# Two bias constants of a four-layer graph network formed apart, with new engine orders

## The chip, the cores and the metric

The kernel runs on the 8 cores of one Trainium2 chip. Each core works on 4 of the 32 graphs, and the cores don't exchange anything. The time is device microseconds of the slowest core; the median of several executions counts.

## What is computed

For each graph x is 256 x 256 (nodes by features) and adj is 256 x 256. Four layers follow one another, each with a residual and a layer norm. Only the first two matter here:

```
# layer 0
query, keyt, value = x Wq' + bq, x Wk' + bk, x Wv' + bv
weight = adj * exp(query keyt');  weight = weight / sum(weight, axis=2)
x = layernorm(x + weight value)
# layer 1
Xw = x Wv + bv;  sj, si = Xw aw[:d], Xw aw[d:]
T = adj * exp(leaky_relu(sj + si' + ab));  T = T / sum(T)
x = layernorm(x + relu(x Wk0 + bk0 + T x Wk1 + bk1 + T T x Wk2 + bk2))
# layer 2: hypergraph convolution, relu, layer norm, hypergraph convolution
# layer 3: x W3a + (adj x / deg) W3b, relu
```

Two scalars of the biases are formed on the chip: bq.bk, which goes into the exponent of layer 0, and (aw_j + aw_i).bv + ab, which goes into the exponent of layer 1.

## The kernel before

Each tensor of a graph is a [128, 2, 256] tile. Products are made in three terms: each factor is split into a high part (rounded by ACT, the functions ending in `_hi`) and a low part (the rest, made by DVE or POOL, ending in `_lo`), and TensorE adds high x high, high x low and low x high in PSUM. The four graphs are interleaved. What each engine does in which order is written out by hand in four strings, PE_ORDER, ACT_ORDER, DVE_ORDER and POOL_ORDER; `walk` calls the named step for the graphs behind the colon. Engines wait for one another only by semaphores, and each engine works strictly in its order: whatever stands behind a waiting step waits too. SyncE issues all DMAs on one queue, in the order weights of layer 0, xT, cols, adjT, biases, x, further weights, adj.

The steps of the first 35 us, for graph g: `xT_hi`, `xT_lo` split the input. `fold_score` multiplies Wk and Wq, `fold_biases` makes the column Wq bk, `fill` is idle work that keeps TensorE going. `t:g` multiplies by the folded weights, `v:g` makes the values, `sT:g` the scores, `eT:g` (ACT) their exponential with the bias c_col, `pT:g` (POOL) times adj, `pT_hi`, `pT_lo` its split, `pv:g` the weighted sum, `z0:g`, `stats0:g`, `norm0:g` the layer norm. `HT:g` and `binv:g` (DVE), `HTb:g` (ACT) and `gram:g` (TensorE) make layer 2's incidence matrix ahead of time. `xb:g` (POOL) adds the value bias to x. `fold_layer1` (TensorE) and `layer1_folded` (DVE) make the columns of layer 1.

The two scalars: DVE's `bias_product` (L657, L659) puts the parts of bq.bk into dots[:, 0], `layer1_aw` (L691, L693, L695) those of the other into dots[:, 1], from the tile cols, which comes by DMA. TensorE's `fold_consts` (L1057) sums both over the partitions with a matrix of ones; it stands between v:1 and sT:0. DVE's `consts` (L685, L686) copies them to e_const and bqbk and so raises qk_cols to 2, which ACT's `v_hi` (L480) and TensorE's v:2 wait for. DVE's order has `layer1_aw` ahead of t_lo:0, the low part for sT:0. TensorE's t:1, t:2 and t:3 wait until v_lo of the graphs 0 to 1, 0 to 2 and all is done (L768).

Of the kernel before, what the change touches and what calls it, by code (L numbers as in the profile page):

```python
# [32 lines left out]
DMA = 16  # L33
# [14 lines left out]
    adj_sum:1 G_hi:1 pT_hi:3 zs:0 y2_hi:0 x1:1 G_hi:2 e1:0 HTb:3 drow:1 y1:0 T_hi:0 x1T_hi:1 drow:2 x1:2 adj_sum:2  # L48
    x1T_hi:2 G_hi:3 w1_hi:0 x1:3 drow:3 zs:1 y2_hi:1 e1:1 zs:2 y2_hi:2 x1T_hi:3 e1:2 adj_sum:3 T_hi:1 y1:1 T_hi:2
    layer3_hi:0 y1:2 layer2_w2_hi:0 x2:0 w1_hi:1 x2_hi:0 zs:3 y2_hi:3 e1:3 w1_hi:2 T_hi:3 y1:3 x2:1 x2_hi:1 arow:2  # L50
    u_hi:0 w1_hi:3 u_hi:1 r:0 x2:2 arow:3 x2_hi:2 sq:0 r_hi:0 x2:3 u_hi:2 r:1 aT_hi:0 x2_hi:3 sq:1 r_hi:1 r:2 u_hi:3
# [9 lines left out]
    w1:2 y2_lo:3 h1:1 stats1:1 x2b:0 u:0 y0:3 h1:2 w1:3 u:1 stats1:2 x2b:1 h1:3 stats1:3 sqs:0 u:2 r_lo:0 x2b:23
    hstat:0 sqs:1 u:3 r_lo:1 yf:0 hstat:1 sqs:2 yf:1 r_lo:2 z3:0 stats3:0 r_lo:3 sqs:3 hstat:2 yf:2 hstat:3 x3T_lo:0
    z3:1 stats3:1 yf:3 z3:2 stats3:2 yb_lo:0 z3:3 stats3:3 x3T_lo:1 z4:0 x3T_lo:2 yb_lo:12 x3T_lo:3 z4:1 yb_lo:3
    z4:23 z4_end:0 outp:3
# [1362 lines left out]
```

## Time and profile before

| what | us |
|---|---|
| median of 3 runs (135.48 to 138.39) | 135.79 |
| the profiled execution | 136.68 |
| its span, slowest core | 133.9 |
| its other cores | 132.4 to 133.8 |
| TensorE busy | 125.4 (94%) |
| VectorE (DVE) busy | 109.8 (82%) |
| POOL busy | 95.5 (71%) |
| ScalarE (ACT) busy | 94.1 (70%) |

Times in the profile count from the first instruction of a core. Each engine is shown with its busy intervals; the time before an instruction in which its engine had nothing to do is put down to what released it.

### The profile page before, as it was taken

The numbers are of one execution on the slowest core, as the hardware profiler recorded it, in microseconds if no ns is written. First come the engines' busy times: TensorE is split into PE (matmuls) and PEld (weight loads), VectorE is DVE, ScalarE is ACT, GpSimd is POOL, SyncE is SP. The second block draws the span as 40 slices with busy tenths as digits, with TensorE's granted clock in tenths as the row PEclk, the third lists the DMA queues.
The fourth block names the chain that finished last, engine by engine and source line by source line (L and its number), as shares of the span: only waits on it lengthen the run. The fifth ranks groups of instructions, "written<-read, shape, count | busy, mean of one in ns | idle before, by whom it ended". The sixth has DMA issues, their size and how long they took to land.

```text
span 133.8 us, 2827 instructions; the slowest of 8 cores (132.4 to 133.9 us)
## 1 busy us (share of the span) xinstructions
PE 125.4 (94%) x964; PEld 120.8 (90%) x964; DVE 109.8 (82%) x357; ACT 94.1 (70%) x200; POOL 95.5 (71%) x121
## 2 busy tenths in 40 slices
...
GB/s 124 196 295 302 347 288 366 312 96 0 5 2 0 157 5 0 0 2 0 5 0 0 0 0 5 0 2 0 0 5 0 0 2 5 0 0 0 78 78 157
DMA packets 5341, 9.49 MB, mean 71 GB/s; under 512 B 720, under 2 KB 2128, under 8 KB 5328
## 3 DMA queue, kind: packets, MB, share of 16 engines
...
q14 instruction: 6, 0.05, 0.1%
...
## 4 chain that ended last, share of the span: by engine, by line
PE 73%; DVE 13%; DMA 5%; issue 3%; SPq 2%; POOL 2%; POOLq 0%; DVEq 0%
PE ps L1013 30%; PE ps L1020 17%; PE ps L1001 13%; DMA cols<-in_cols 5%; PE ps L1316 3%; PE ps L1177 3%; SPq L241 1%; PE ps L1165 1%; PE ps L1170 1%; DVE sm L754 1%; POOL edge L316 1%; DVE dots L693 1%; SPq L244 1%; DVE sm L764 1%; DVE dots L695 1%
## 5 line engine op out<-in xcount | busy, mean ns | idle before, releaser
L322 POOL TENSOR_TENSOR sm<-sm,minus_half 128x2 f32<-128x2 f32 (+1 forms) x16 | 12.7, 794 | 8.0 <-DVE sm L765 7.6
L316 POOL TENSOR_TENSOR feat<-rest,feat 128x512 fp32r<-128x512 f32 x12 | 15.9, 1332 | 1.8 <-ACT feat L438 1.7
L438 ACT ACTIVATE feat<-rest 128x512 fp32r<-128x512 f32 x12 | 7.4, 628 | 5.6 <-DVE rest L922 4.3
L1001 PE MATMUL ps<-wk_hi,feat 128*128 128x512 f32 x32 | 10.6, 398 | 0.0
L316 POOL TENSOR_TENSOR feat<-wide,feat 128x512 fp32r<-128x512 f32 x4 | 5.1, 1282 | 7.0 <-ACT feat L438 7.0
L768 DVE TENSOR_TENSOR val<-ps,val 128x512 fp32r<-128x512 f32 x12 | 8.2, 684 | 2.0 <-ACT val L438 1.8
L361 POOL TENSOR_TENSOR bufa<-bufa,adjT 128x512 f32<-128x512 f32 x4 | 5.2, 1295 | 6.0 <-ACT bufa L494 6.0
L1013 PE MATMUL ps<-feat,edge 128*128 128x256 f32 x64 | 9.4, 289 | 0.0
L1013 PE MATMUL ps<-val,edge 128*128 128x258 f32 x64 | 9.3, 287 | 0.0
L438 ACT ACTIVATE val<-ps 128x512 fp32r<-128x512 f32 x12 | 7.2, 604 | 2.5 <-PE ps L1020 2.5
L1013 PEld LDWEIGHTS ps<-val,edge 128*128 128x128 f32 x64 | 8.2, 189 | 0.1
L1013 PEld LDWEIGHTS ps<-feat,edge 128*128 128x128 f32 x64 | 8.2, 189 | 0.1
L1013 PE MATMUL ps<-w_hi,edge 128*128 128x258 f32 x32 | 8.1, 291 | 0.0
L586 ACT ACTIVATE wide<-ps,cols 128x256 f32<-128x256 f32 x16 | 6.3, 472 | 2.5 <-PE ps L1020 2.5
L369 POOL TENSOR_TENSOR wide<-wide,adjT 128x512 f32<-128x512 f32 x4 | 5.2, 1291 | 3.9 <-ACT wide L556 3.9
L1013 PE MATMUL ps<-w_lo,edge 128*128 128x258 f32 x32 | 7.9, 282 | 0.0
L1013 PE MATMUL ps<-feat,w_hi 128*128 128x256 f32 x32 | 7.8, 284 | 0.0
L316 POOL TENSOR_TENSOR edge<-adjT,edge 128x512 fp32r<-128x512 f32 x4 | 5.6, 1409 | 2.8 <-ACT edge L438 2.8
L1013 PE MATMUL ps<-feat,w_lo 128*128 128x256 f32 x32 | 7.6, 278 | 0.0
L438 ACT ACTIVATE edge<-wide 128x512 fp32r<-128x512 f32 (+1 forms) x8 | 6.7, 842 | 0.9 <-POOL wide L369 0.9
L1001 PEld LDWEIGHTS ps<-wk_hi,feat 128*128 128x128 f32 x32 | 6.0, 189 | 1.5
L438 ACT ACTIVATE feat<-wide 128x512 fp32r<-128x512 f32 x4 | 2.4, 629 | 6.1 <-DMA wide<-in_xT 6.1
...
## 6 DMA issues: line engine op xcount, KB each, us to landing
wide<-in_xT SPq DMA_DIRECT2D x4, 256.0 KB, 7.2
adjT<-in_adjT SPq DMA_DIRECT2D x4, 256.0 KB, 7.6
wide<-in_x SPq DMA_DIRECT2D x4, 256.0 KB, 10.0
wide<-in_adj SPq DMA_DIRECT2D x4, 256.0 KB, 12.2
...
```

Source lines behind the costliest of these rows:

```text
L316: pool.tensor_tensor(lo, full, hi.bitcast(F32), ALU.subtract).then_inc(s[done], 1)
L322: pool.tensor_tensor(rstd[g][:, ts], veps[g][:, ts], minus_half[:, ts], ALU.pow).then_inc(s["rs"], 1)
L361: pool.tensor_tensor(E0[g], E0[g], adjT[g][:, :, :], ALU.mult).then_inc(s["pT"], 1)
L369: pool.tensor_tensor(E1[g], E1[g], adjT[g][:, :, :], ALU.mult).then_inc(s["T"], 1)
L438: act.activation(hi, full, ACT.Copy).then_inc(s[done], 1)
L586: last = act.activation(R2[g][:, k, :], hidden(g, k), ACT.Relu, bias=b1_col[:, k:k + 1])
L768: dve.tensor_tensor(lo, full, hi.bitcast(F32), ALU.subtract).then_inc(s[done], 1)
L1001: last = pe.matmul(out, lhs(k, a), rhs(k, b), start=(k == 0 and m == 0), stop=(k == kt - 1 and m == 2))
L1013: pe.matmul(out, lhs(i, k, a), rhs(i, k, b), start=(i % per_bank == 0 and k == 0 and m == 0), stop=False)
L1020: last = pe.matmul(out, lhs(i, k, a), rhs(i, k, b), start=False, stop=((i + 1) % per_bank == 0 and k == kt - 1))
L1177: last = pe.transpose(bank(g, 0)[:, d, tl(j)], X[:, j, tl(d)], ident[:, :])
L1316: last = pe.matmul(out, feat[g][:, a, k, tl(j)], w3[b][:, k, :], start=(n == 0 and k == 0 and m == 0), stop=(alone and n == len(outs) - 1 ...
```

## The change

bq.bk is now summed in fold_biases, behind the columns of Wq bk, and copied by score_cols, so qk_cols rises once, to 1. The scalar of layer 1 is summed in fold_layer1, into a free column of another bank (mm_e), and copied by layer1_folded. fold_consts and consts are gone. The four orders are laid anew; of them the diff below shows the first lines, up to some 35 us, and the lines on yb, x3T and aN.

```diff
 PE_ORDER = """
-    warm_up:0 fold_score:0 fold_biases:0 fill:0 t:0 v:01 fold_consts:0 sT:0 v:23 t:12 pv:0 sT:1 t:3 gram:0
-    fold_layer1:0 sT:2 pv:1 drow:0 sT:3 gram:1 x1T:0 pv:2 y2:0 siT:0 gram:2 drow:1 pv:3 y10:0 drow:2 x1T:1 gram:3
+    warm_up:0 fold_score:0 fill:0 fold_biases:0 t:0 v:01 sT:0 v:2 t:1 v:3 t:2 pv:0 sT:1 t:3 gram:0 sT:2
+    fold_layer1:0 pv:1 drow:0 sT:3 x1T:0 gram:1 pv:2 y2:0 siT:0 gram:2 pv:3 drow:1 y10:0 drow:2 x1T:1 gram:3 z1:0
...
-    ag:0 x3T:2 yb:1 ya:1 x3T:3 yb:2 ag:1 ya:2 yb:3 ag:2 ya:3 ag:3 ag_end:0
+    ag:0 x3T:2 yb:1 ya:1 yb:2 x3T:3 ag:1 ya:2 yb:3 ag:2 ya:3 ag:3 ag_end:0
 ACT_ORDER = """
-    xT_hi:0 score_hi:0 value_hi:0 xT_hi:1 t_hi:0 xT_hi:23 v_hi:01 eT:0 HTb:0 v_hi:23 pT_hi:0 t_hi:1 HTb:1 t_hi:2
-    layer1_hi:0 eT:1 HTb:2 pT_hi:1 G_hi:0 t_hi:3 eT:2 adj_sum:0 x1:0 drow:0 pT_hi:2 layer2_w1_hi:0 eT:3 x1T_hi:0
+    xT_hi:0 score_hi:0 value_hi:0 xT_hi:12 t_hi:0 xT_hi:3 v_hi:01 HTb:0 eT:0 v_hi:2 t_hi:1 pT_hi:0 HTb:1 v_hi:3
+    t_hi:2 layer1_hi:0 eT:1 HTb:2 G_hi:0 pT_hi:1 t_hi:3 eT:2 x1:0 adj_sum:0 drow:0 pT_hi:2 adj_sum:1 x1T_hi:0 eT:3
...
 DVE_ORDER = """
-    start:0 score_col:0 score_cols:0 score_lo:0 bias_product:0 value_lo:0 layer1_aw:0 t_lo:0 consts:0 HT:0 binv:0
-    v_lo:0 HT:1 v_lo:1 HT:2 v_lo:2 binv:1 v_lo:3 HT:3 t_lo:1 z0:0 layer1_bias:0 binv:2 t_lo:2 stats0:0 layer1_lo:0
-    layer1_folded:0 dinv:0 G_lo:0 t_lo:3 z0:1 stats0:1 binv:3 adeg:0 x1T_lo:0 z0:2 scol:0 G_lo:1 dinv:1 adeg:1
+    start:0 bias_product:0 score_col:0 score_lo:0 value_lo:0 score_cols:0 t_lo:0 HT:0 v_lo:0 binv:0 v_lo:1 HT:1
+    binv:1 HT:2 v_lo:2 layer1_aw:0 HT:3 t_lo:1 layer1_bias:0 v_lo:3 z0:0 binv:2 t_lo:2 stats0:0 layer1_lo:0 G_lo:0
+    dinv:0 layer1_folded:0 t_lo:3 z0:1 stats0:1 binv:3 adeg:0 x1T_lo:0 z0:2 scol:0 G_lo:1 dinv:1 adeg:1 y2_lo:0
...
 POOL_ORDER = """
-    xT_lo:0123 pT:0 xb:0 pT_lo:0 xb:1 pT:1 norm0:0 pT_lo:1 pT:2 xb:2 pT_lo:2 norm0:1 pT:3 xb:3 pT_lo:3
+    xT_lo:0123 xb:0 pT:0 pT_lo:0 xb:1 pT:1 norm0:0 pT_lo:1 pT:2 xb:2 pT_lo:2 norm0:1 pT:3 xb:3 pT_lo:3
...
-    norm2:3 yf_lo:2 norm3:1 yf_lo:3 norm3:2 aT_lo:1 norm3:3 aT_lo:2 norm4:0 aT_lo:3 norm4:123 norm4_end:0
+    norm3:1 yf_lo:3 norm3:2 aT_lo:1 norm3:3 aN:3 aT_lo:2 norm4:0 aT_lo:3 norm4:123 norm4_end:0
...
-        mm_qk_col, mm_consts = ps[2][:, 1, 0:2], ps[2][:, 1, 2:4]
+        mm_qk_col, mm_bqbk = ps[2][:, 1, 0:2], ps[2][:, 1, 2:3]
+        mm_e = ps[3][:, 1, 304 + 2 * DT:305 + 2 * DT]
...
             def v_hi_(g):
                 act.wait_ge(s["v_ps"], g + 1)
-                act.wait_ge(w["qk_cols"], 2)
+                act.wait_ge(w["qk_cols"], 1)
...
             def score_cols(_):
                 dve.wait_ge(w["score_bias"], 1)
-                dve.tensor_copy(qk_col[:, :], mm_qk_col).then_inc(w["qk_cols"], 1)
-
-            def consts(_):
-                dve.wait_ge(w["score_bias"], 2)
-                dve.wait_ge(w["ld_cols"], DMA)
-                dve.tensor_tensor(e_const[:, :], mm_consts[:, 1:2], ab_col, ALU.add)
-                dve.tensor_copy(bqbk[:, :], mm_consts[:, 0:1]).then_inc(w["qk_cols"], 1)
+                dve.tensor_copy(qk_col[:, :], mm_qk_col)
+                dve.tensor_copy(bqbk[:, :], mm_bqbk).then_inc(w["qk_cols"], 1)
...
             def layer1_folded(_):
                 dve.wait_ge(w["layer1"], 1)
+                dve.wait_ge(w["ld_cols"], DMA)
+                dve.tensor_tensor(e_const[:, :], mm_e, ab_col, ALU.add)
...
+                pe.wait_ge(w["dots"], 1)
+                pe.matmul(mm_bqbk, ones[:, :], dots[:, 0:1], start=True, stop=True).then_inc(w["score_bias"], 1)
-
-            def fold_consts(_):
-
-                pe.wait_ge(w["dots"], 2)
-                pe.matmul(mm_consts, ones[:, :], dots[:, 0:2], start=True, stop=True).then_inc(w["score_bias"], 1)
 
             def fold_layer1(_):
...
                 pe.wait_ge(s["v_lo"], G)
+                pe.wait_ge(w["dots"], 2)
+                pe.matmul(mm_e, ones[:, :], dots[:, 1:2], start=True, stop=True)
...
                 if g == G - 2:
-                    pe.wait_ge(w["qk_cols"], 2)
+                    pe.wait_ge(w["qk_cols"], 1)
```

## Rows read from the trace of the kernel before

**Rows 1.** Spans of the cores and their mean granted TensorE clock.

```profile
core 0: 133.9 us, clock 0.991
...
core 6: 133.4 us, clock 0.996
core 7: 133.8 us, clock 0.991
```

**Rows 2.** Core 0, busy us (count) of PE, PEld, DVE, ACT, POOL by stretch.

```profile
60.00:80.00 20.00, 20.00 (x158) 19.36 (x157) 16.53 (x44) 12.91 (x25) 17.95 (x16) 1.00 0.01 1
```

**Rows 3.** Core 0, timeline of TensorE: start, us, line; in brackets idle before.

```profile
12.58 0.65 PE L1020 MATMUL ps<-v_hi,feat 128*128 128x258 f32 x4
14.41 0.38 PE L1057 MATMUL ps<-dots,ones 128*128 128x2 f32 x2 [1.19 <-DVE dots L695]
14.66 1.20 PE L1013 MATMUL ps<-feat,edge 128*128 128x256 f32 x8
...
22.10 1.12 PE L1013 MATMUL ps<-val,edge 128*128 128x258 f32 x8
...
31.44 0.74 PE L1020 MATMUL ps<-val,edge 128*128 128x258 f32 x4 [0.63 <-POOL edge L316]
```

**Rows 4.** Timeline of TensorE, fold_consts on core 6 and on core 7.

```profile
13.65 0.28 PE L1057 MATMUL ps<-dots,ones 128*128 128x2 f32 x2
...
14.31 0.39 PE L1057 MATMUL ps<-dots,ones 128*128 128x2 f32 x2 [1.15 <-DVE dots L695]
```

**Rows 5.** Core 0, timeline of VectorE.

```profile
11.94 1.20 DVE L693 TENSOR_TENSOR dots<-cols 128x2 f32<-128x2 f32 x1
13.18 1.18 DVE L695 TENSOR_TENSOR dots<-dots 128x1 f32<-128x1 f32 x1
14.28 0.86 DVE L777 SCALAR_TENSOR_TENSOR edge<-ps,qk_col,edge 128x256 fp32r<-128x256 f32 x2
...
15.20 0.40 DVE L799 TENSOR_SCALAR_CACHE_REDUCE GB<-adjT 128x256 fp32r<-128x256 f32 x1
...
15.98 0.17 DVE L805 TENSOR_SCALAR sm<-sm 128x2 f32<-128x2 f32 x1
...
16.67 0.68 DVE L768 TENSOR_TENSOR val<-ps,val 128x512 fp32r<-128x512 f32 x1
...
24.74 0.42 DVE L699 TENSOR_TENSOR bk_bc<-bufb 128x256 f32<-128x256 f32 x1
25.19 0.43 DVE L701 TENSOR_TENSOR bk_bc<-bk_bc,bufb 128x256 f32<-128x256 f32 x1
...
34.40 0.76 DVE L764 TENSOR_SCALAR sm<-sm 128x2 f32<-128x2 f32 x1
```

**Rows 6.** Core 0, timeline of POOL: xT_lo, pT:0 and pT_lo:1.

```profile
10.58 3.77 POOL L316 TENSOR_TENSOR feat<-wide,feat 128x512 fp32r<-128x512 f32 x3 [1.88 <-ACT feat L438]
17.57 1.30 POOL L361 TENSOR_TENSOR bufa<-bufa,adjT 128x512 f32<-128x512 f32 x1 [3.22 <-ACT bufa L494]
...
30.10 1.28 POOL L316 TENSOR_TENSOR edge<-bufa,edge 128x512 fp32r<-128x512 f32 x1
```

**Rows 7.** Core 0, timeline of ScalarE: v_hi:0, eT:0 and half of HTb:0.

```profile
15.37 0.26 ACT L480 ACTIVATE sm<-ps,bqbk 128x2 f32<-128x2 f32 x1 [3.10 <-DVE bqbk L686]
...
16.63 0.86 ACT L494 ACTIVATE bufa<-ps,sm 128x256 f32<-128x256 f32 x2
17.34 0.94 ACT L508 ACTIVATE work<-GB,sm 128x256 fp32r<-128x256 f32 x2
```

**Rows 8.** Core 0, two DMAs: issue on SyncE, then KB and us to landing.

```profile
4.48 2.13 SPq L241 DMA_DIRECT2D adjT<-in_adjT  x3
...
7.41 0.71 SPq L241 DMA_DIRECT2D wide<-in_x  x1
...
adjT<-in_adjT SPq DMA_DIRECT2D x1, 256.0 KB, 8.6
...
wide<-in_x SPq DMA_DIRECT2D x1, 256.0 KB, 9.1
```

More of the change, by code:

```diff
@@ L44 @@
+    fold_layer1:0 pv:1 drow:0 sT:3 x1T:0 gram:1 pv:2 y2:0 siT:0 gram:2 pv:3 drow:1 y10:0 drow:2 x1T:1 gram:3 z1:0
+    x1T:2 y2:12 siT:1 drow:3 z2:0 siT:2 x1T:3 spread_layer2:0 y10:12 z1:1 y2:3 z1:2 siT:3 z2:1 uT:0 y10:3 z2:2
+    arow:2 z1:3 uT:1 h:0 z2:3 h:1 arow:3 uT:2 y:0 h:2 uT:3 y:1 h:3 u2:0 y:23 x3T:0 u2:1 yb:0 u2:2 ya:0 u2:3 x3T:1
+    ag:0 x3T:2 yb:1 ya:1 yb:2 x3T:3 ag:1 ya:2 yb:3 ag:2 ya:3 ag:3 ag_end:0
 """
 ACT_ORDER = """
-    xT_hi:0 score_hi:0 value_hi:0 xT_hi:1 t_hi:0 xT_hi:23 v_hi:01 eT:0 HTb:0 v_hi:23 pT_hi:0 t_hi:1 HTb:1 t_hi:2
@@ L47 @@
-    layer1_hi:0 eT:1 HTb:2 pT_hi:1 G_hi:0 t_hi:3 eT:2 adj_sum:0 x1:0 drow:0 pT_hi:2 layer2_w1_hi:0 eT:3 x1T_hi:0
[L48 to L51, printed above, removed]
@@ L52 @@
-    yf_hi:0 sq:2 r_hi:2 r:3 yf_hi:1 r_hi:3 sq:3 x3:0 x3T_hi:0 yf_hi:23 yb_hi:0 x3:1 aT_hi:1 x3:2 x3T_hi:1 own:0 x3:3
-    x3T_hi:2 aT_hi:2 yb_hi:12 aT_hi:3 x3T_hi:3 own:1 outp:0 yb_hi:3 outp:123
+    xT_hi:0 score_hi:0 value_hi:0 xT_hi:12 t_hi:0 xT_hi:3 v_hi:01 HTb:0 eT:0 v_hi:2 t_hi:1 pT_hi:0 HTb:1 v_hi:3
+    t_hi:2 layer1_hi:0 eT:1 HTb:2 G_hi:0 pT_hi:1 t_hi:3 eT:2 x1:0 adj_sum:0 drow:0 pT_hi:2 adj_sum:1 x1T_hi:0 eT:3
+    G_hi:1 layer2_w1_hi:0 pT_hi:3 x1:1 zs:0 y2_hi:0 e1:0 G_hi:2 drow:1 HTb:3 adj_sum:2 y1:0 T_hi:0 x1T_hi:1 drow:2
@@ new lines @@
+    x1:2 x1T_hi:2 G_hi:3 w1_hi:0 x1:3 drow:3 zs:1 y2_hi:1 e1:1 zs:2 y2_hi:2 adj_sum:3 e1:2 T_hi:1 layer3_hi:0 y1:1
+    x1T_hi:3 T_hi:2 x2:0 y1:2 w1_hi:1 x2_hi:0 zs:3 y2_hi:3 w1_hi:2 e1:3 layer2_w2_hi:0 T_hi:3 y1:3 x2:1 x2_hi:1
+    u_hi:0 w1_hi:3 u_hi:1 r:0 x2:2 x2_hi:2 sq:0 r_hi:0 r:1 r_hi:1 u_hi:2 arow:2 x2:3 x2_hi:3 sq:1 r:2 sq:2 aT_hi:0
+    arow:3 u_hi:3 r_hi:2 yf_hi:0 r:3 sq:3 r_hi:3 yf_hi:1 x3:0 x3T_hi:0 yf_hi:23 x3:1 yb_hi:0 aT_hi:1 x3:2 x3T_hi:1
+    own:0 aT_hi:2 x3T_hi:2 yb_hi:1 x3:3 yb_hi:2 x3T_hi:3 aT_hi:3 own:1 yb_hi:3 outp:0123
@@ L61 @@
[L61 to L64, printed above, removed]
+    start:0 bias_product:0 score_col:0 score_lo:0 value_lo:0 score_cols:0 t_lo:0 HT:0 v_lo:0 binv:0 v_lo:1 HT:1
+    binv:1 HT:2 v_lo:2 layer1_aw:0 HT:3 t_lo:1 layer1_bias:0 v_lo:3 z0:0 binv:2 t_lo:2 stats0:0 layer1_lo:0 G_lo:0
```

23 lines of the change are left out of this document (12 added, 11 removed).

## The prediction

> **What bounds the kernel now.** I read the spans of the cores first, then how busy each engine is by stretch, then who TensorE waits for, then the order of time on each engine up to 35 us. Cores 0 and 7 end last, at 133.9 and 133.8 us; core 6 follows at 133.4 [rows 1]. In the middle TensorE never pauses: it is busy for all of 60 to 80 us [rows 2]. So what is saved early arrives at the end only if it makes TensorE's own queue shorter or removes a pause from it. On core 0 the pauses that matter are two. At 14.41 the small product L1057 (fold_consts) had waited 1.19 us for DVE's L695, and at 31.44 the low terms of pv:1 had waited 0.63 us for POOL's pT_lo:1 [rows 3]. Core 7 has the first pause too, 1.15 us; on core 6 the same product starts at 13.65 with no wait [rows 4]. Its row stands for six of the eight cores: the wait that the change is about is a matter of two cores, and these are the two that set the time.
>
> Why those two: L693 and L695 are sums over two numbers and last 1.20 and 1.18 us, where a neighbour of that size, L805, lasts 0.17 [rows 5]. POOL runs three 1.26 us instructions without a gap from 10.58, which end at 11.84, 13.09 and 14.35 [rows 6]; L693 ends at 13.14 and L695 at 14.36, each just behind one of them. L764, a tensor_scalar, is held in the same way, 0.76 [rows 5]. So a small DVE instruction on SBUF data waits out the POOL instruction that it meets. The Trainium skill (SBUF — State Buffer, section "Who interferes with whom") tells this as an exclusive lock on ports that VectorE and GpSimd share, taken by VectorE instructions with two SBUF inputs and by copy, cast and tensor_scalar in their two-port form, the later one waiting for the whole of the earlier; the three rows agree.
>
> **The sum is made against the profiled execution:** span 133.9, time 136.68, so 2.8 us lie around the span. The median of the runs shown, 135.79, is 0.9 below it; I carry the difference in span over to the median.
>
> **The constants.** On core 0 TensorE was done with v:1 at 14.41 - 1.19 = 13.22. The pair of records of L1057 cost 14.66 - 14.41 = 0.25 [rows 3]. After the change one such pair (bq.bk) stands in fold_biases, ahead of t:0, and another (e_const) in fold_layer1. A pair can't cost less than nothing, and 0.25 is the nearest row; I take 0.25 each. So sT:0 can start at 13.22 + 0.25 = 13.47 in place of 14.66, and the second pair gives back 0.25: net 14.66 - 13.47 - 0.25 = 0.94 us saved on cores 0 and 7, and 0.25 lost on the six others (one pair goes, two come).
>
> Is sT:0 ready then? It needs t_hi:0 and t_lo:0. ACT had been idle for 3.10 us before 15.37, so all copies ahead of v_hi:0, t_hi:0 among them, were over by 12.27 [rows 7]; moving xT_hi:2 ahead of t_hi:0 can't make it later than that. t_lo:0 (0.86) stood at 14.28 only because L695 was ahead of it [rows 5]. Now it ends by 12.27 + 0.86 = 13.13. The extra copy of bq.bk on DVE and the addition in layer1_folded are small instructions on PSUM, hidden under TensorE's queue; uncovered they would cost about 0.15 each (estimate from L805).
>
> **HTb:0 ahead of eT:0, xb:0 ahead of pT:0.** adjT of graph 0 is issued at 4.48 and lands 8.6 later, at 13.08 [rows 8]. On DVE HT:0 then takes 15.98 - 15.20 = 0.78, v_lo:0 0.68 and binv:0 16.67 - 15.98 = 0.69 [rows 5]: 13.13 + 0.78 + 0.68 + 0.69 = 15.28. HTb:0 is two pairs of at most 0.94 [rows 7], say 1.7, so eT:0 starts at 17.0, where it was at 16.63. This eats nearly the whole lead of the exponentials. xb:0 needs x of graph 0, issued at 7.41 and landing 9.1 later, at 16.51 [rows 8]; with 1.30 like pT:0 [rows 6] it ends at 17.81, and eT:0 (0.86) at 17.86: the two meet, so it costs nothing.
>
> What is late next is pv:0. Between sT:0 (14.66) and pv:0 (22.10) TensorE runs five products of twelve matmuls, 7.44 us or 1.49 each [rows 3]. The new order has the same five, so pv:0 is due at 13.47 + 7.44 = 20.91. pT:0 ends at 17.86 + 1.30 = 19.16; a copy of about 0.6 on ACT and pT_lo:0, 1.28, bring the low part to about 21.1, and it is wanted about 1.0 after 20.91. It just fits, and the 0.94 survives if DVE keeps up (first rival).
>
> **layer1_bias ahead of z0:0.** L699 and L701 stood between z0:0 and stats0:0, 0.42 + 0.43 = 0.85 us [rows 5]. stats0:0 feeds norm0:0 on POOL, which stands ahead of pT_lo:1 (30.10), for which pv:1 waited 0.63 [rows 3, 6]. Taking 0.85 out of that chain removes the 0.63, if DVE isn't later at z0:0. The bounds are nothing and 0.63; I take 0.63, as 0.85 is more. fold_layer1 now follows sT:2, just ahead of pv:1: the same products, no cost.
>
> **The rest of the orders.** Past 45 us the swaps are of neighbours that were ready (arow, x2b, r_lo, yb:2 before x3T:3), and aN:3 moves late on POOL. They lie under a TensorE that is busy throughout [rows 2], so I put them at nothing. Uncovered, one POOL or DVE instruction is late by up to 1.3 us (the 1.30 of rows 6).
>
> **Sum.** Core 0: 133.9 - 0.94 - 0.63 = 132.3; core 7: about 132.3. Core 6: 133.4 + 0.25 - 0.63 = 133.0, and it is now the slowest. 133.9 - 133.0 = 0.9, so the time is 135.79 - 0.9 = 134.9. The likeliest case's own range is 134.5 to 135.4: one pair cheaper, or half of the 0.63 left.
>
> **Rivals.**
> (a) Slower: the collision moves to binv:1. Its place is DVE between HT:1 and HT:2. By the walk above DVE reaches binv:1 at 15.28 + 0.68 + 0.78 = 16.74 on core 0, and xb:0, now first on POOL, starts at 16.51 and is followed at once by pT:0. If its first small instruction waits for 17.81 and the next for 19.1, the rest follow by 19.6; then HT:2 and v_lo:2 end at 19.6 + 0.78 + 0.68 = 21.1. t:2 waits for v_lo:2 and is due at 20.91 - 1.49 = 19.42: 1.7 us of new pause, more than the 1.19 gained, and everything on DVE behind it, layer1_aw, t_lo:1, layer1_bias, z0:0, stats0:0, comes that much later and meets xb:1 and pT:1 in turn. Price on core 0: 1.7 - 1.19 + 0.25 = 0.8, less 0.63 where the pause before pv:1 goes all the same, up to 0.6 more where it grows: 135.79 + 0.2 to + 1.4, or 136.0 to 137.2. It decides as soon as x lands before DVE has begun binv:1 and eT:0 is ready when xb:0 ends. For it: the held rows 5, and both times on core 0. Against: where x lands earlier there is a gap between xb:0 and pT:0 into which the 0.69 of binv:1 fits. Chance 0.22.
> The Trainium skill (same section) speaks for this rival: by it a second VectorE instruction of that kind must wait again for each GpSimd instruction that it finds running, which gives the 136.0 to 137.2 and not 134.9; whether they meet is what no row of the kernel before shows.
> (b) No change, 135.4 to 136.0: cores 0 and 7 fall by 0.94, but stats0:0 comes no earlier, the 0.63 stays, and core 6 with its 0.25 is slowest: 133.65, a time of 135.5. For it: eT:0 at 17.0 is no earlier than before. Chance 0.20.
> (c) More: every core loses the 0.63 and core 6 the 0.25 cost as well, with a small pause elsewhere closed: 133.8 to 134.5. Chance 0.10.
>
> **How the numbers follow.** The forecast 134.9 has 0.44, (a) 0.22, (b) 0.20, (c) 0.10. The remaining 0.04 is a new pause past 45 us. The range takes in the upper half of (c) and most of (a): 134.1 to 136.9. A change of 2% is 2.7 us, about what a measurement of this kernel can tell from no change. All pauses of core 0 named here come to 1.8, so faster by 2% has 0.02. Slower by 2% needs (a) on top of its price, or a new pause of its own: 0.05. Within 2%: 0.93.
>
> **What would show it.** Right: L1057's successor causes no pause, sT:0 starts near 13.5 on a core with an early start, the wait for pT_lo:1 is gone, and core 0 and core 7 end with the others. Wrong by (a): small instructions of binv:1 lasting near 1.2 us, and t:2 (L1001 on qk) waiting for v_lo:2. Wrong by (b): the 0.63 before pv:1's low terms as before. Wrong altogether: a pause of TensorE between 45 and 126 us.

## The result and the profile after

The changed kernel takes 137.7 us (median; 136.82 to 137.98) against 135.7 for the kernel before on the same chip: a ratio of 1.014, with an interval of 1.008 to 1.020. It is slower by some 1.4%, where 134.9 was forecast; whether by as much as 2%, the interval leaves open. The profiled execution took 136.82, its span is 135.0. (Ratios and their 95% intervals, here and below, leave out executions that lie over 1.5% above the fastest of their kernel.)

The spans of the cores and their granted clock come first, as in [rows 1]:

```profile
core 0: 134.0 us, clock 0.991
core 1: 131.9 us, clock 0.997
core 2: 135.0 us, clock 0.992
core 3: 135.0 us, clock 0.991
core 4: 132.2 us, clock 0.991
core 5: 132.0 us, clock 0.990
core 6: 131.3 us, clock 0.997
core 7: 134.2 us, clock 0.991
```

The cores have fallen into two kinds. Cores 1, 4, 5 and 6 (the early cores below) end at 131.3 to 132.2, earlier than any core in the profile of before; cores 0, 2, 3 and 7 (the late cores) end at 134.0 to 135.0, and one of them sets the time. Which cores are late changes from execution to execution: in the three other executions the slowest was core 6, core 2 and core 1. So the change did bring what was hoped for, on half of the cores here, and something else on the others. Core 1 and core 2 are compared below.

TensorE on core 1 (start, us, line; in brackets idle before): sT:0, pv:1 and its low terms, which answer to [rows 3, 4].

```profile
13.03 1.11 PE L1011 MATMUL ps<-feat,edge 128*128 128x256 f32 x8
...
28.28 1.20 PE L1011 MATMUL ps<-val,edge 128*128 128x258 f32 x8
29.63 0.75 PE L1018 MATMUL ps<-val,edge 128*128 128x258 f32 x4
```

The same on core 2, with the two places where it paused ahead of pv:1:

```profile
13.95 1.11 PE L1011 MATMUL ps<-feat,edge 128*128 128x256 f32 x8
...
20.23 0.47 PE L999 MATMUL ps<-feat,qk_hi 128*128 128x256 f32 x2 [0.35 <-DVE val L766]
...
25.30 0.48 PE L999 MATMUL ps<-feat,qk_hi 128*128 128x256 f32 x2 [0.54 <-DVE val L766]
...
32.76 0.74 PE L1018 MATMUL ps<-val,edge 128*128 128x258 f32 x4 [1.11 <-POOL edge L317]
```

Nothing waits for a constant any more on either core, and on core 1 pv:1's low terms follow with next to no wait (29.63 - 28.28 - 1.20 = 0.15). On core 2 three pauses have come: ahead of t:2 and of t:3 (L999), which wait for DVE's v_lo (L766), and ahead of pv:1's low terms, longer than before. Core 2 started sT:0 0.92 later than core 1. That is not the change's doing: in the kernel before it was 14.11 - 13.09 = 1.02 later. 0.92 + 0.35 + 0.54 + 1.11 = 2.9 of the 3.1 us between the two spans.

What delays v_lo is seen on VectorE of core 2 (these rows answer to [rows 5]):

```profile
16.33 0.85 DVE L803 TENSOR_SCALAR sm<-sm 128x2 f32<-128x2 f32 x1
...
17.62 1.17 DVE L813 TENSOR_TENSOR sm<-sm,binv_hi 128x2 f32<-128x2 f32 x1
...
20.00 1.20 DVE L687 TENSOR_TENSOR cols<-cols 128x2 f32<-128x2 f32 x1
...
22.98 1.12 DVE L695 TENSOR_TENSOR bk_bc<-bufb 128x256 f32<-128x256 f32 x1
...
26.05 0.98 DVE L803 TENSOR_SCALAR sm<-sm 128x2 f32<-128x2 f32 x1
```

and on POOL of the same core (answering to [rows 6]):

```profile
15.87 1.29 POOL L357 TENSOR_TENSOR wide<-wide,bv_bc 128x512 f32<-128x512 f32 x1 [1.89 <-DMA wide<-in_x]
17.49 1.29 POOL L362 TENSOR_TENSOR bufa<-bufa,adjT 128x512 f32<-128x512 f32 x1 [0.33 <-ACT bufa L495]
19.90 1.28 POOL L317 TENSOR_TENSOR edge<-bufa,edge 128x512 fp32r<-128x512 f32 x1 [1.11 <-ACT edge L439]
22.52 1.29 POOL L357 TENSOR_TENSOR wide<-wide,bv_bc 128x512 f32<-128x512 f32 x1 [1.34 <-DMA wide<-in_x]
25.71 1.30 POOL L362 TENSOR_TENSOR bufa<-bufa,adjT 128x512 f32<-128x512 f32 x1 [1.90 <-ACT bufa L495]
29.64 1.15 POOL L323 TENSOR_TENSOR sm<-sm,minus_half 128x2 f32<-128x2 f32 x1 [2.64 <-DVE sm L763]
```

Each of the five long DVE rows ends with a POOL instruction: L803 at 17.18 with xb:0 (17.16), L813 of the same binv:1 at 18.79 with pT:0 (18.78), L687 of layer1_aw at 21.20 with pT_lo:0 (21.18), L695 of layer1_bias, 0.42 when free, at 24.10 just behind xb:1 (23.81), and L803 of binv:2 at 27.03 with pT:1 (27.01). v_lo:2 stands behind the first two, v_lo:3 behind the next two as well. stats0:0 comes late at the end of the row, POOL's norm0:0 (29.64, idle for 2.64) waits for it, and pT_lo:1 behind norm0:0 is what pv:1 waited for.

On core 1 the same five places look like this on VectorE:

```profile
16.36 0.52 DVE L803 TENSOR_SCALAR sm<-sm 128x2 f32<-128x2 f32 x1
...
18.81 0.15 DVE L687 TENSOR_TENSOR cols<-cols 128x2 f32<-128x2 f32 x1
...
21.33 0.42 DVE L695 TENSOR_TENSOR bk_bc<-bufb 128x256 f32<-128x256 f32 x1 [0.51 <-DMA bufb<-in_bk]
```

One short hold in binv:1, and the rest fits between POOL's instructions. What sorts the cores is the gap between the end of xb:0 and the start of pT:0. Where L803, the first small instruction of binv:1, waits for the end of xb:0, L813, the last of them, starts 0.46 later (core 2: 17.62 - 17.16). It is free only if pT:0 has not started by then. On core 5 it just gets through (VectorE, then POOL):

```profile
17.36 0.16 DVE L813 TENSOR_TENSOR sm<-sm,binv_hi 128x2 f32<-128x2 f32 x1
```

```profile
17.46 1.30 POOL L362 TENSOR_TENSOR bufa<-bufa,adjT 128x512 f32<-128x512 f32 x1 [0.57 <-ACT bufa L495]
```

The gaps are 1.10, 0.75, 0.59 and 0.56 us on cores 4, 1, 6 and 5, but 0.33, 0.29, 0.14 and 0 on cores 2, 3, 0 and 7: those above 0.46 are the four early cores, those below it the four late ones.

TensorE in the middle is as busy as in [rows 2], so nothing has come there (busy us by stretch, core 0):

```profile
60.00:80.00 20.00, 20.00 (x157) 19.29 (x156) 17.13 (x46) 11.95 (x23) 17.83 (x16) 1.00 0.00 1
```

### The profile page after: what moved, and what is told of

The parts are those of the page before. It is cut to its first block, busy times and chain, and to the rows that moved or that the text cites. A ratio compares the mean times of both kernels' runs of the same rounds, so it can differ in the third digit from the quotient of the medians.

```text
span 135.0 us, 2832 instructions; the slowest of 8 cores (131.3 to 135.0 us)
## 1 busy us (share of the span) xinstructions
PE 126.2 (93%) x966; PEld 121.4 (90%) x966; DVE 109.8 (81%) x357; ACT 94.7 (70%) x200; POOL 93.9 (70%) x121
## 4 chain that ended last, share of the span: by engine, by line
PE 68%; DVE 18%; POOL 7%; issue 4%; ACT 1%; POOLq 0%; DVEq 0%
PE ps L1011 24%; PE ps L1018 14%; PE ps L999 10%; PE ps L1312 3%; PE ps L1031 3%; PE ps L1173 3%; PE ps L1024 2%; DVE GB L797 2%; POOL feat L317 2%; DVE val L766 2%; DVE edge L775 2%; POOL w_lo L422 2%; POOL sm L323 1%; DVE sm L803 1%; PE ps L1161 1%
## 5 line engine op out<-in xcount | busy, mean ns | idle before, releaser
L323 POOL TENSOR_TENSOR sm<-sm,minus_half 128x2 f32<-128x2 f32 (+1 forms) x16 | 11.8, 740 | 11.2 <-DVE sm L763 10.8
L999 PE MATMUL ps<-wk_hi,feat 128*128 128x512 f32 x32 | 10.7, 401 | 0.0
L766 DVE TENSOR_TENSOR val<-ps,val 128x512 fp32r<-128x512 f32 x12 | 8.2, 687 | 1.0 <-ACT val L439 1.0
L362 POOL TENSOR_TENSOR bufa<-bufa,adjT 128x512 f32<-128x512 f32 x4 | 5.2, 1293 | 3.5 <-ACT bufa L495 3.5
L999 PEld LDWEIGHTS ps<-wk_hi,feat 128*128 128x128 f32 x32 | 6.0, 189 | 1.4
L357 POOL TENSOR_TENSOR wide<-wide,bv_bc 128x512 f32<-128x512 f32 x4 | 5.2, 1295 | 2.2 <-DMA wide<-in_x 2.2
L1312 PE MATMUL ps<-w_hi,feat 128*128 128x256 f32 x32 | 6.6, 283 | 0.0
```

The lines of the kernel that those rows point to most:

```text
L323: pool.tensor_tensor(rstd[g][:, ts], veps[g][:, ts], minus_half[:, ts], ALU.pow).then_inc(s["rs"], 1)
L357: pool.tensor_tensor(x[g], x[g], bv_bc[:, None, :].to_broadcast([P, NT, D]), ALU.add).then_inc(s["xb"], 1)
L362: pool.tensor_tensor(E0[g], E0[g], adjT[g][:, :, :], ALU.mult).then_inc(s["pT"], 1)
L766: dve.tensor_tensor(lo, full, hi.bitcast(F32), ALU.subtract).then_inc(s[done], 1)
L999: last = pe.matmul(out, lhs(k, a), rhs(k, b), start=(k == 0 and m == 0), stop=(k == kt - 1 and m == 2))
L1312: last = pe.matmul(out, feat[g][:, a, k, tl(j)], w3[b][:, k, :], start=(n == 0 and k == 0 and m == 0), stop=(alone and n == len(outs) - 1 ...
```

## Experiments

Theory A is rival (a) of the prediction: small VectorE instructions on SBUF data that meet one of POOL's 1.3 us instructions cost the time. Against it stand B, that other parts of the new orders cost it, and C, that a single place carries it. (In the expectations from e5 on, C is that the waiting only moves to another place.) All ratios are to the kernel before on the same chip. Edits are to the changed kernel unless said otherwise. The runs are named e1 to e17, and the diffs show only the parts of a line that move.

**The constants without the new orders (e4).** The old four orders, with fold_consts and consts taken out, bias_product at the front and layer1_aw behind v_lo:2.

```diff
-    start:0 score_col:0 score_cols:0 score_lo:0 bias_product:0 value_lo:0 layer1_aw:0 t_lo:0 consts:0 HT:0
+    start:0 bias_product:0 score_col:0 score_cols:0 score_lo:0 value_lo:0 t_lo:0 HT:0
-    v_lo:2 binv:1 v_lo:3 HT:3
+    v_lo:2 layer1_aw:0 binv:1 v_lo:3 HT:3
```

> The orders of the kernel before, and of the change only the two constants: fold_consts and consts taken out, bias_product moved to DVE's front (score_cols needs it), layer1_aw moved from ahead of t_lo:0 to behind v_lo:2. My prediction's sum for the constants: cores with the pause at fold_consts gain 0.94 us, the others lose 0.25, the 0.63 us pause before pv:1 stays: 135.2 to 135.9, ratio 0.995 to 1.002. If the constants themselves are what costs time (three pairs of records on TensorE, layer1_aw in a worse place): 137 us or more, like the changed kernel.

Measured: 0.997 (0.993 to 1.001), spans 133.0 to 133.5 and one of 134.8. The wait for the constant is gone, and pv:1's low terms wait longer than the 0.63 of [rows 3], so little is left at the end:

```profile
30.95 0.74 PE L1018 MATMUL ps<-val,edge 128*128 128x258 f32 x4 [0.89 <-POOL edge L317]
```

So the code change is harmless; the loss is in the orders. So is the gain on the early cores of the changed kernel, 131.3 to 132.2.

**POOL's xb taken out (e3).** The result then lacks the value bias.

```diff
-                pool.tensor_tensor(x[g], x[g], bv_bc[:, None, :].to_broadcast([P, NT, D]), ALU.add).then_inc(s["xb"], 1)
+                pool.memset(idle[g][:, :], 0.0).then_inc(s["xb"], 1)
```

> Changed kernel without the addition of the value bias to x (xb is left out; a two-element memset on POOL keeps its place and its semaphore, so the result lacks that bias). Theory A: POOL's four 1.29 us instructions are gone, binv:1 and layer1_bias meet nothing but pT:0 and pT_lo:0, the pause before t:2 goes, stats0:0 comes 1 to 2 us earlier on the slow cores: 134 to 136 us, ratio 0.985 to 1.0. Theory B: at most POOL's own time is saved, which is off the path here: 137 us or more.

Measured: 0.989 (0.983 to 0.994); seven spans of 132.3 to 133.2. With POOL's four xb gone and the orders as they are, the pauses ahead of t:2 are gone on all cores and those ahead of t:3 on all but one: they are POOL's doing. On core 3 layer1_bias waited 1.76 for its load, binv:2 behind it was held all the same, 1.24 us, and the core ended at 136.4. Four others of the ten executions had such a core too (135.3 to 136.3), so over all ten the median is 136.69, against 137.08 for the kernel before.

**binv:1 moved (e1), or xb:0 and pT:0 exchanged (e2).**

```diff
-    binv:1 HT:2 v_lo:2 layer1_aw:0 HT:3
+    HT:2 v_lo:2 binv:1 layer1_aw:0 HT:3
```

> Changed kernel, with one step moved in DVE's order: binv:1 from ahead of HT:2 to behind v_lo:2. Theory A (DVE's small SBUF instructions of binv:1 wait out POOL's xb:0 and pT:0, and all behind them on DVE comes late): HT:2 and v_lo:2 no longer wait, so the pause of TensorE before t:2 (0.5 to 0.7 us on the slow cores) goes; binv:1 falls into the gap between pT:0 and pT_lo:0 near 19 us. Most cores then end like the changed kernel's fast ones, at 131.5 to 132.5; a time of 134.5 to 136.5, ratio to the kernel before 0.99 to 1.005. What may stay is the collision at binv:2 with pT:1. Theory B (it is HTb:0 ahead of eT:0 and the order of ACT and TensorE, not collisions): nothing changes, 137.5 (ratio 1.014), half of the cores at 134 to 136.

Measured: 1.013 (0.999 to 1.028), a miss. The pause ahead of t:2 was gone, but on core 1 layer1_aw's L689 now took 1.28 and layer1_bias's L695 1.25, and t:3 waited 1.4. Three cores without a hold ended at 131.6 to 132.3, five at 134.0 to 136.9.

```diff
-    xT_lo:0123 xb:0 pT:0 pT_lo:0
+    xT_lo:0123 pT:0 xb:0 pT_lo:0
```

> Changed kernel, with POOL's pT:0 ahead of xb:0 again, as in the kernel before. Theory A: binv:1 near 16.3 us meets no POOL instruction until pT:0 starts near 17.5, so the first hold of 0.85 us goes and v_lo:2 comes in time for t:2; but xb:0 follows pT:0 to 20 us and layer1_aw meets it. 135 to 137 us, some cores still slow. Theory B: xb:0 is in no one's way, 137.5 as the changed kernel.

Measured: 1.004 (1.000 to 1.007), all spans 133.7 to 135.5. binv:1 was free on all cores, since POOL stood idle until 17.4; now xb:0 at 18.6 met layer1_aw on every core (1.17 and 1.22 on core 1). So C falls for binv:1: the hold goes to whichever small instruction stands there next.

**layer1_aw and layer1_bias behind stats0:0**, both with binv:1 behind v_lo:2 (e5, shown), both without (e6), and layer1_bias (e7) or layer1_aw (e8) alone.

```diff
-    binv:1 HT:2 v_lo:2 layer1_aw:0 HT:3 t_lo:1 layer1_bias:0 v_lo:3 z0:0 binv:2 t_lo:2 stats0:0 layer1_lo:0 G_lo:0
+    HT:2 v_lo:2 binv:1 HT:3 t_lo:1 v_lo:3 z0:0 binv:2 t_lo:2 stats0:0 layer1_aw:0 layer1_bias:0 layer1_lo:0 G_lo:0
```

> The changed kernel with three groups of small VectorE operations put elsewhere in VectorE's order, nothing else: binv:1 behind v_lo:2, layer1_aw and layer1_bias behind stats0:0 (so none of the three stands ahead of v_lo:1 to v_lo:3 and z0:0 any more). Theory A, small SBUF operations stand in front of what TensorE waits for and wait out a GpSimd instruction of about 1.3 us: TensorE's pauses ahead of t:2 (0.35 to 0.78), t:3 (0.5 to 1.4) and pv:1's low terms (1.1) in the slow cores go, so all eight spans come near those of the changed kernel's undisturbed cores, 131.3 to 133, and the ratio to the kernel before is 0.97 to 0.99. Rival B, the other engines' orders cost the time (HTb:0 ahead of eT:0 on ScalarE, xb:0 ahead of pT:0 on GpSimd): the ratio stays 1.005 to 1.02. Rival C, the waiting only moves on, to binv:2 or the statistics behind z0:0: spans of 133 to 135 on some cores, 0.99 to 1.005.

> The changed kernel with layer1_aw and layer1_bias behind stats0:0; binv:1 stays ahead of v_lo:2. Theory A: the pause ahead of t:2 (0.35 to 0.8, on the cores where xb:0 and pT:0 meet binv:1) stays, those ahead of t:3 and pv:1 shrink; spans 131.5 to 133.5, ratio 0.98 to 1.00. If binv:1 alone were the cause, spans of 134 to 135 on the slow cores and 1.00 to 1.015.

> The changed kernel with layer1_bias alone behind stats0:0. Theory A: v_lo:3 and z0:0 no longer stand behind its two sums (0.42 each, up to 1.2 when GpSimd is at work) nor behind the landing of its input (0.5 to 0.9); the pause ahead of t:3 goes where layer1_aw isn't held, the ratio is 0.985 to 1.005. If layer1_aw or binv:1 carries the loss, 1.005 to 1.015.

> The changed kernel with layer1_aw alone behind stats0:0. Theory A: one group of up to 1.2 less ahead of t_lo:1, layer1_bias and v_lo:3; binv:1 and layer1_bias can still be held: 0.995 to 1.01, spans up to 134.5. If layer1_aw carries the loss: 0.98 to 0.99.

Measured: 1.037 (1.033 to 1.041), 1.032 (1.021 to 1.043), 1.000 (0.997 to 1.003) and 1.002 (0.998 to 1.007). The first two are wide misses, and they taught most. On core 0 of the first little was held up to 27 us (one row, 0.46); but layer1_lo, three sums of 128x512 with both inputs in SBUF, now stood behind 1.3 us of layer1_aw and layer1_bias. VectorE:

```profile
27.17 4.05 DVE L711 TENSOR_TENSOR wk_lo<-rest,wk_hi 128x512 fp32r<-128x512 f32 x3
```

POOL at that time:

```profile
28.96 1.72 POOL L362 TENSOR_TENSOR bufa<-bufa,adjT 128x512 f32<-128x512 f32 x1
```

and TensorE:

```profile
32.43 0.66 PE L1183 MATMUL ps<-ident,sm 128*128 128x128 f32 x2 [2.64 <-DVE sm L825]
32.74 2.06 PE L1011 MATMUL ps<-feat,edge 128*128 128x256 f32 x8
```

In the changed kernel layer1_lo takes 1.89 (core 1), because it lies beside norm0:0, POOL's sums over two numbers. Moved back it met pT_lo:1 and pT:2, took 4.05, and stretched POOL's 1.30 to 1.72. dinv:0 behind it came late, and drow:0 (L1183) waited 2.64 (2.6 on four cores, 4.1 on the other four). The single moves lengthened layer1_lo less (2.98 on core 0 with either moved) and paid a pause of 0.5 to 1.0 at drow:0 on all their cores; with layer1_aw moved, two cores also waited 1.0 for the constant itself. Even so each of them alone won back the whole loss of the changed kernel, with binv:1 where it was. So no single place carries the loss.

**Is it the pause, or the clock behind it (e11)?** Behind that pause of 2.64 the eight matmuls of sT:3 took 2.06 in place of 1.20. Twenty idle matmuls were put between pv:1 and drow:0 of that kernel.

```diff
-    fold_layer1:0 pv:1 drow:0
+    fold_layer1:0 pv:1 keep:0 drow:0
```

> e5_all_three_later with 20 matmuls of 128x128 of constants (0.11 us each, 2.3 us in all, a result that nothing reads) on TensorE between pv:1 and drow:0, where it paused 2.6 (four cores) or 4.1. Theory A, half of the loss of that kernel is not the pause but the lower clock behind it (sT:3's eight matmuls took 2.06 there in place of 1.12): on cores with a pause of 2.6 the granted clock stays 1.00 up to 40 us, spans fall by 1 to 2.5, and the ratio from 1.037 to 1.02 or less. Rival: the clock falls whatever TensorE does there, or the pauses alone count: spans unchanged, 1.03 to 1.045.

Measured: 1.026 (1.021 to 1.031), and spans of 137.0 to 138.0 where they had been 134.7 to 139.4. Busy us by stretch, TensorE first, then the granted clock (last but two), core 0, first without and then with them:

```profile
30.00:35.00 5.00, 2.57 (x12) 2.60 (x13) 4.83 (x15) 2.03 (x8) 3.24 (x3) 0.70 0.01 3
```

```profile
30.00:35.00 5.00, 5.00 (x46) 5.00 (x45) 4.86 (x13) 1.77 (x7) 3.71 (x3) 1.00 0.00 1
```

TensorE with them:

```profile
31.23 4.63 PE L1048 MATMUL ps<-ones 128*128 128x128 f32 x40
35.69 0.38 PE L1188 MATMUL ps<-ident,sm 128*128 128x128 f32 x2
35.83 1.20 PE L1011 MATMUL ps<-feat,edge 128*128 128x256 f32 x8
```

The idle work was twice as long as meant (each of them is two records, 4.63 us together), longer than the pause it filled, so the ratio fell less than to the 1.02 expected. Yet it paid: from drow:0 to the end core 0 took 135.4 - 32.43 = 103.0 without it and 137.3 - 35.69 = 101.6 with it. (The two ran on different chips; on the second the clock was lower around 15 to 25 us, ahead of the stretch compared.) The execution without it has the same comparison in itself: core 1 paused for 2.63 and kept its clock,

```profile
30.00:35.00 5.00, 2.37 (x20) 2.09 (x19) 4.83 (x15) 2.45 (x10) 3.50 (x3) 1.00 0.02 6
```

and took 134.7 - 32.90 = 101.8 from drow:0 to the end. So the lower clock cost core 0 1.2 to 1.4 us, and it doesn't follow every pause of this length.

**layer1_bias behind stats0:1**, layer1_aw behind binv:2; binv:1 behind v_lo:2 (e9, shown), or where it was (e10).

```diff
-    binv:1 HT:2 v_lo:2 layer1_aw:0 HT:3 t_lo:1 layer1_bias:0 v_lo:3 z0:0 binv:2 t_lo:2 stats0:0
+    HT:2 v_lo:2 binv:1 HT:3 t_lo:1 v_lo:3 z0:0 binv:2 layer1_aw:0 t_lo:2 stats0:0
-    dinv:0 layer1_folded:0 t_lo:3 z0:1 stats0:1 binv:3
+    dinv:0 layer1_folded:0 t_lo:3 z0:1 stats0:1 layer1_bias:0 binv:3
```

> The changed kernel with binv:1 behind v_lo:2, layer1_aw behind binv:2 and layer1_bias behind stats0:1. Nothing stands ahead of v_lo:1 to v_lo:3 and z0:0, and nothing ahead of layer1_lo:0 and dinv:0 either, which e5 and e6 had pushed 1.3 us later, into GpSimd's pT_lo:1 and pT:2 (there three sums took 4.05 in place of 1.89, and drow:0 waited 2.6). Theory A, it is the place of the small SBUF work against GpSimd's 1.3 us instructions that sets the time: pauses ahead of t:2, t:3 and drow:0 gone on most cores, spans 131.5 to 133.5, ratio 0.975 to 0.99. Rival C, the waiting only moves, to binv:2 or the sums of layer1_bias behind stats0:1: 0.99 to 1.005.

> As e9_bias_behind_stats, but binv:1 ahead of v_lo:2 as in the changed kernel. Theory A: up to two holds of 1.2 behind xb:0 and pT:0 on the cores where x lands late, a pause of 0.4 to 1.2 ahead of t:2 or t:3 there: 0.985 to 1.0. Were binv:1 the main cause of the loss, 1.00 to 1.015, as the changed kernel.

Measured: 1.007 (1.004 to 1.010) and 1.011 (1.005 to 1.017). In the first all pauses up to 35 us over 0.2 were gone, and all cores were alike (134.3 to 135.5); but layer1_bias (0.85) now stood ahead of x1T_lo:0, binv:3's last row was held, and y10:0 waited. VectorE and TensorE of core 0:

```profile
35.91 1.14 DVE L813 TENSOR_TENSOR sm<-sm,binv_hi 128x2 f32<-128x2 f32 x1
```

```profile
37.98 0.39 PE L1011 MATMUL ps<-wk_hi,feat 128*128 128x258 f32 x1 [1.45 <-DVE feat L766]
```

**Work taken out of VectorE's row ahead of x1T_lo:0.** layer1_bias and binv:3 go behind x1T_lo:0: in e9 (e12), in the changed kernel (e13, shown; the place that layer1_bias leaves, ahead of v_lo:3, is not), and in the kernel with the old orders, e4 (e14).

```diff
-    stats0:1 binv:3 adeg:0 x1T_lo:0 z0:2
+    stats0:1 adeg:0 x1T_lo:0 layer1_bias:0 z0:2 binv:3
```

> e9_bias_behind_stats with layer1_bias and binv:3 moved on from behind stats0:1 to behind x1T_lo:0 (layer1_bias ahead of z0:2, binv:3 behind it). There VectorE had no idle time from 22 to 38 us and x1T_lo:0 came 1.0 to 1.5 late for y10:0. Theory A', what decides is the sum of VectorE's work and holds ahead of x1T_lo:0 as one chain, wherever in it a hold falls: with about 0.85 + 0.75 (+ a hold of 1.1) taken out of it, the pause ahead of y10:0 goes, no other comes, spans 131.5 to 134, ratio 0.98 to 0.997. Rival C, each place opens a new wait (z0:2 and binv:3 held by GpSimd behind 36 us, gram:2 or siT:1 late): 1.00 to 1.01.

> The changed kernel with layer1_bias (from ahead of v_lo:3) and binv:3 (from behind stats0:1) moved behind x1T_lo:0; binv:1 and layer1_aw stay where the change put them, so their holds behind xb:0 and pT:0 stay. Theory A': the chain up to x1T_lo:0 has 1.6 us less of work, which pays for one hold of 1.2: pauses ahead of t:2 stay 0.4 to 0.8, those ahead of t:3 and pv:1 go; spans 131.5 to 133.5 on all cores, ratio 0.98 to 0.995. If the holds of binv:1 and layer1_aw decide by their place: spans of 134 to 135 stay, 1.00 to 1.015.

> e4_constants_alone (the orders of before, the constants formed apart) with the same two moves, layer1_bias and binv:3 behind x1T_lo:0. Theory A': 0.84 to 1.6 less ahead of pv:1 and y10:0; the pause of 0.9 ahead of pv:1's low terms, which e4 had on all cores, shrinks or goes, ratio 0.985 to 0.995. If that pause has another cause (GpSimd's own order): 0.995 to 1.0, as e4.

Measured: 1.040 (1.035 to 1.045), 1.035 (1.031 to 1.040) and 1.041 (1.036 to 1.046), three misses of one kind. VectorE and TensorE of core 1 in the second:

```profile
34.46 1.55 DVE L697 TENSOR_TENSOR bk_bc<-bk_bc,bufb 128x256 f32<-128x256 f32 x1
...
37.28 1.10 DVE L808 TENSOR_TENSOR work<-adjT,work 128x2 fp32r<-128x2 f32 x1
...
38.49 2.18 DVE L813 TENSOR_TENSOR sm<-sm,binv_hi 128x2 f32<-128x2 f32 x1
```

```profile
40.92 0.69 PE L1214 MATMUL ps<-ident,sm 128*128 128x128 f32 x2 [4.82 <-DVE sm L836]
```

On this core y10:0 was reached without a pause, as theory A' said. But POOL has hardly any idle time from 28 to 40 us there, the moved instructions were held by 1.1, 1.0 and 2.0 us, and scol:0 behind them kept siT:0 (L1214) waiting for 4.8. So A' fell in its second half, "wherever in it a hold falls": the place behind x1T_lo:0 is worse than the one left. What the misses have in common is again small VectorE instructions held by POOL.

**An order with fewer meetings (e15).** pT:0 ahead of xb:0, as in e2, which leaves POOL idle up to 17.4; and layer1_aw, the only group held there, goes into that idle time too.

```diff
-    v_lo:0 binv:0 v_lo:1 HT:1 binv:1 HT:2 v_lo:2 layer1_aw:0 HT:3
+    v_lo:0 binv:0 layer1_aw:0 v_lo:1 HT:1 binv:1 HT:2 v_lo:2 HT:3
-    xT_lo:0123 xb:0 pT:0 pT_lo:0
+    xT_lo:0123 pT:0 xb:0 pT_lo:0
```

> The changed kernel with GpSimd's pT:0 ahead of xb:0 (as e2_xb_behind_pT) and VectorE's layer1_aw ahead of v_lo:1, behind binv:0. In e2 GpSimd stood idle from 13.8 to 17.4 us on every core, binv:0 and binv:1 were not held there, and layer1_aw, behind v_lo:2, was held for 1.2 twice by xb:0 at 18.6. Theory A, it is which small SBUF operations meet a 1.3 us instruction of GpSimd: all of them up to 17.4 now lie in that gap, nothing is held ahead of v_lo:3, TensorE's pauses ahead of t:2, t:3 and pv:1 go on nearly all cores, spans 131.3 to 132.8 (as the changed kernel's undisturbed cores), ratio 0.978 to 0.992. Theory A', VectorE's chain has no spare time at all, so the 0.45 of layer1_aw and the later HT:1, binv:1 make v_lo:1 and v_lo:2 late: a pause of about 0.4 ahead of t:1 or t:2, spans 132 to 133.5, 0.985 to 1.0. Rival C, a new place is held (the sums of layer1_bias by xb:1, binv:2 by pT:1): 1.0 to 1.015.

Measured: 0.989 (0.984 to 0.994), so 2.5% better than the changed kernel (0.989 / 1.014 = 0.975). Between e2 (1.004) and this only the place of layer1_aw differs. TensorE's and ACT's orders are those of the changed kernel, HTb:0 ahead of eT:0 among them, so B falls. Six of the eight spans are about those of the early cores:

```profile
core 0: 133.6 us, clock 0.991
core 1: 131.2 us, clock 0.997
core 2: 131.9 us, clock 0.990
core 3: 132.3 us, clock 0.992
core 4: 135.6 us, clock 0.983
...
```

No pause over 0.3 us came ahead of t:1 or t:2. What holds core 4 is another thing, on VectorE:

```profile
22.82 0.43 DVE L695 TENSOR_TENSOR bk_bc<-bufb 128x256 f32<-128x256 f32 x1 [2.79 <-DMA bufb<-in_bk]
```

layer1_bias now comes so early that it waits for its load, with v_lo:3 and z0:0 behind it; then binv:2 meets pT:1 (0.90), and t:3 and pv:1 pause 1.11 and 1.13. In six others of the twelve executions, too, the slowest core ended at 134.8 to 136.2; the remaining five have none above 134.4.

**That load earlier**, in e15 (e16) and in the changed kernel alone (e17).

```diff
-            packed("ld_layer1", stage[3], "Wk12")
             packed("ld_bk", bufb[2][:, :, :].rearrange("p t n -> p (t n)"), "bk01")
             packed("ld_bk", bufb[3][:, 0, :], "bk2")
+            packed("ld_layer1", stage[3], "Wk12")
```

> e15_both_in_the_gap with SyncE's two loads of layer 1's key bias (0.38 MB in all) one place forward, ahead of the 0.5 MB load of Wk12. In e15 layer1_bias waited 0.7 to 2.8 us for that landing (20.5 to 22.8 us), v_lo:3 and z0:0 behind it; the two slow cores (133.6, 135.6) were those with the latest landings (22.0, 22.8). Theory A, that wait is what is left: with landings some 1.5 us earlier no core waits over 1.0 there, all spans lie at 131 to 132.7, ratio 0.972 to 0.987. Rival: Wk12, now later, makes layer1_hi on ScalarE (22.4 us) late, eT:1 behind it: spans of 132.5 to 134, 0.985 to 1.0.

> The changed kernel with the same two loads forward and nothing else. Theory A, the holds of binv:1, layer1_aw and layer1_bias carry its loss and the landing only adds to it on single cores (0.5 to 0.7): about as the changed kernel, spans of 134 to 135 on the slow cores, 1.00 to 1.015. If layer1_bias's landing carried the loss: 0.98 to 0.995.

Measured: 0.987 (0.983 to 0.991), with seven spans of 131.8 to 133.1 and one of 134.9; and 1.014 (1.010 to 1.018) for the changed kernel, which is its own ratio. So the load is no part of the loss of the changed kernel. In the first the wait is gone from six cores (0.5 and 1.2 on the others), but the sums of layer1_bias now meet pT_lo:0 (1.3 to 1.45 on most); the slowest core, 7, was held in binv:2 twice, by xb:1 and pT:1 (1.11 and 1.22). This is the best version that was run: some 2.7% under the changed kernel (0.987 / 1.014). Against e15 the intervals overlap, but only three of its twelve executions had a core above 134.1.

e17 also repeats the sorting by the gap: binv:1 got through on core 4 alone, with 0.50 us between xb:0 and pT:0; on the seven others, with 0.44 and less, it was held behind xb:0 and pT:0. On two of these, cores 3 and 5, only layer1_aw was held after that (0.82 and 0.89), neither layer1_bias nor binv:2; they had no pause ahead of t:3 and ended at 132.9, so the first meetings alone cost little.

## Why the prediction was wrong

The sign was wrong because rival (a) happened, which had 0.22.

**The constants.** Right. sT:0 started at 13.32 on core 0, where 13.47 was worked out, and no core waits for a constant. The pair in fold_layer1 costs less than 0.25: in the timeline of core 1 its two records start at 27.24 and the next product at 27.38, 0.14. (So did fold_consts on a core without the wait: on core 6 of the kernel before the next product starts at 13.79, 0.14 behind the 13.65 of [rows 4].) e4 shows this part alone at 0.997.

**The step that failed** is "xb:0 ahead of pT:0 ... the two meet, so it costs nothing", with its condition, "the 0.94 survives if DVE keeps up". Its times were sound in order and about 1 us late (xb:0 at 15.43 and not 16.51, eT:0 at 15.97 and not 17.0 on core 0). The error was in what the step counted: it priced the exchange for ACT, POOL and TensorE, and VectorE's small instructions were left to a rival, although [rows 5, 6] had shown on the kernel before that they wait POOL out. With the old order the idle time of [rows 6], 3.22 us ahead of pT:0, lay under binv:0 and the parts around it. The new order put xb:0 into that idle time, and binv:1, layer1_aw and layer1_bias, all ahead of a v_lo, beside xb:0 itself, pT:0, pT_lo:0 and xb:1. What the runs show in place of "it costs nothing" is pauses of 2.0 us on core 2 (0.35 + 0.54 + 1.11) and of 1.7 to 2.2 on the other three late cores. Rival (a) said that eT:0 must be ready when xb:0 ends; a gap of up to 0.33 was enough for the second hold, and 0.56 was not.

**Its chance.** The walk that put binv:1 at 16.74 and xb:0 at 16.51 already had them meet, and the gap on which "against" rested was 0.05 us by the prediction's own numbers (xb:0 ends at 17.81, eT:0 at 17.86). By those numbers (a) was the likeliest case for core 0, and its 0.22 was too low. And with eight cores the slowest counts: a meeting on any one core was enough, while the forecast needed all eight free.

**Its price.** On a core the pause ahead of t:2 was 0.35 to 0.78, not 1.7; the rest came as (a) said, further down: t:3 0.54 and 0.75 on two cores, pv:1 1.1 on all four. The profiled 136.82 lies inside its 136.0 to 137.2; the median, 137.7, lies 0.5 above. The slowest cores of the timed runs, 135.7 to 136.2, show a mean clock of 0.982, which no part of the prediction had. What such a core looks like is seen in e17, whose cores 1 and 6 have pauses alike (0.64, 0.32 and 1.10; 0.84, 0.43 and 1.09) but spans of 135.0 and 135.8. TensorE's sT:3, first core 1, then core 6:

```profile
33.47 1.20 PE L1011 MATMUL ps<-feat,edge 128*128 128x256 f32 x8
```

```profile
33.63 1.93 PE L1011 MATMUL ps<-feat,edge 128*128 128x256 f32 x8
```

On core 6 the granted clock was 0.69 from 30 to 35 us, on core 1 it was 1.00 (busy us by stretch, core 1, then core 6; the clock is the last number but two):

```profile
30.00:35.00 5.00, 3.69 (x29) 3.39 (x30) 4.83 (x17) 4.84 (x16) 4.92 (x5) 1.00 0.00 0
```

```profile
30.00:35.00 5.00, 3.90 (x20) 3.69 (x21) 4.42 (x15) 4.15 (x13) 4.68 (x6) 0.69 0.00 2
```

So behind its pause core 6 ran a while at 1.2 GHz, the lower of the two levels. That the timed runs of the changed kernel lost their last 0.5 us in this way is likely, as their mean clock is the same; it wasn't traced in those runs.

**layer1_bias ahead of z0:0.** Half right. On the four early cores the pause ahead of pv:1 is gone, and there the sum holds: less 0.63 and plus 0.25, cores 1, 4 and 5 should go from 132.5, 133.0 and 132.4 to 132.1, 132.6 and 132.0, and ended at 131.9, 132.2 and 132.0. Core 6 ended at 131.3 and not at 133.0; its pause had been 1.06 and not core 0's 0.63, and it started sT:0 0.53 earlier in this execution (13.26 against 13.79). On the late cores the pause grew to 1.1, because stats0:0 came late after all ("if DVE isn't later at z0:0" was the condition). That layer1_bias also stands ahead of v_lo:3 and can wait for its load was not seen; e17 shows that the load didn't matter in the changed kernel.

**The rest of the orders at nothing.** Right: TensorE is busy for all of 60 to 80 us, as before, and no core has a pause of over 0.4 us behind pv:1.

The Trainium skill (SBUF — State Buffer, section "Who interferes with whom") speaks of an exclusive lock held for a whole instruction, with the one that issues first winning. The rows agree in both directions: DVE's L813 took 1.17 in place of 0.16 behind pT:0, and in e5 POOL's L362 took 1.72 in place of 1.30 behind a sum of layer1_lo.
